# Attention kernel: exponentials times token-major input instead of projected values, W_out W_v applied to the result, and the next g projection moved between two output products

## Chip, cores and metric

The kernel runs on one core of a Trainium2 chip. The metric is the device time of one execution in microseconds (us). Engines: TensorE (PE), VectorE (DVE), ScalarE (ACT), GpSimd (POOL), SyncE (SP, which issues most transfers).

## What is computed

The input x is (32, 256, 32, 32): 32 images (batches) of 1024 tokens with 256 channels. For each image

```python
qkv = einsum('oc,bchw->bohw', w_in, x) + b_in
q, k, v = split(qkv, 3, axis=1)
attn = softmax(q^T k / sqrt(256))        # 1024 x 1024, over the keys
h = v attn^T
out = einsum('oc,bchw->bohw', w_out, h) + b_out + x
```

All in fp32. W_q and W_k are folded into one matrix (at), so that a score is x^T (A x) plus a bias per key (sk); W_out and W_v are folded into wv, so that "values" are already outputs. The bias of v goes into the residual (fb).

## The kernel before, in words

Every fp32 product is made of three products of rounded parts (PASSES, line 234): each operand has a "hi" part, rounded to fp32r, and a "lo" part, the rest. So each projected or exponentiated tile is first rounded by ACT (hi) and then subtracted by DVE or POOL (lo).

A batch has two halves j of 512 query tokens; the 1024 key tokens are 8 tiles kt of 128. Per batch:

- *Projection* (`project`, line 746; 12 tiles in the order of PROJECTIONS, line 60): g tiles (A x, 4 tiles of 128x512, 6 matmuls each) and v tiles (x^T wv, 8 tiles of 128x258, 6 matmuls each; column 256 is the key bias). ACT rounds (`round_proj`, L388 and L393) and copies the key bias (L391); DVE makes the lo part (`split_proj`, L584 and L588).
- *Scores* (`scores`, line 736, L732): per half 8 tiles of 6 matmuls of 512 columns into a ring of four PSUM banks. ACT takes each tile out with its key bias (`take_scores`, L402). DVE runs the maximum over the key tiles in PSUM bank mx (`max_step_of`, L489, L493), then brings the maximum over partitions to all of them (`maximum_everywhere`, L498 to L518, result in PSUM bank mb).
- DVE subtracts the maximum in four chunks of 128x1024 (L570), ACT takes the exponential (L409) and rounds it (L416), POOL makes the lo part (`split_p`, L289) and the sums over the keys (`sum_chunk` L301, `sum_pair` L307).
- *Values* (`values`, line 795, L806): per half 48 matmuls of 512 columns into banks pv0 and pv1, over all keys. e_hi and e_lo exist once, so the rounding of a chunk waits until the values of the half before have read it (pv_done).
- DVE inverts the sums (`divide` steps 0 to 3, L524 to L565) and scales pv into o (`scale_output`, L597); POOL adds the residual (L313); SP stores.
- x of the next batch: SP loads raw (one buffer), ACT rounds it (`round_x`, L374), POOL makes x_lo (`split_x`, L283). x_hi and x_lo exist once.

The order on each engine is written out by hand, and every engine works strictly through its own list; semaphores connect them. PE's order per batch b:

```python
for kt in range(KT): scores(b, 0, kt)
values(b - 1, 1, 1 - par)
for kt in range(KT): scores(b, 1, kt)
values(b, 0, par)
for t in range(PROJ): project(b + 1, 1 - par, t)
```

So the values of half 1 are computed in the next batch. On POOL (line 326): residual of half 0 of the batch before, four splits of exponentials, residual of half 1, first sum, x splits of the next batch, two sums, pair sum; then for half 1 four splits, three sums, pair sum. On DVE (line 677): division for the batch before, half 0; maxima of half 0 (with the scaling in between); maximum everywhere; subtraction; division and scaling of half 1 of the batch before; maxima of half 1; and so on. ACT's mix of exponentials, roundings and projections of half 1 is in ACT_ORDER (line 72).

Of the kernel before, what the change touches and what calls it, by code (L numbers as in the profile page):

```python
# [31 lines left out]
def attention_program(nc, x, w_in, b_in, w_out, b_out, out):  # L32
    B, C, H, W = x.shape
    P = 128
# [13 lines left out]
    VW = C + 2  # L48
    LINE = 512
    VROW = C + LINE // 4  # L50
# [4 lines left out]
    PROJ = GT + KT  # L55
    MAXES = KT - 1
    assert HALVES == 2 and B % 2 == 0 and SCORES % RING == 0 and PROJ % RING == 0


    PROJECTIONS = []  # L60
    for th in range(HALVES):
        PROJECTIONS += [("g", th, cb) for cb in range(CB)]
        PROJECTIONS += [("v", th, kt) for kt in range(KT // HALVES * th, KT // HALVES * (th + 1))]


    SCALES = 4
    DIVIDE = SCALES + CB

    ACT_ORDER = "E0 E1 R0 E2 R1 E3 P0 P1 P2 R2 P3 P4 P5 R3"
    DVE_ORDER = "M0 M1 M2 M3"

    ACT_ORDER_FIRST = "P0 E0 P1 P2 E1 P3 R0 P4 P5 P6 P7 E2 P8 R1 P9 E3 P10 P11 R2 R3"
    DVE_ORDER_FIRST = "M0 P0 M1 P1 P2 M2 P3 P4 P5 M3 P6 P7"

    assert CHUNKS == 4 and CB == 2 and PROJ >= 10

    PROJECTIONS_FIRST = [p for p in PROJECTIONS if p[0] == "g"] + [p for p in PROJECTIONS if p[0] == "v"]  # L80

    def order(text):
        steps = [(step[0], int(step[1:])) for step in text.split()]
        done = sum(kind == "P" for kind, _ in steps)
        return steps + [("P", t) for t in range(done, PROJ)]

    def proj_at(b, r):
        return (PROJ + SCORES) * b + r  # L90

    def score_at(b, j, kt):
        return (PROJ + SCORES) * b + PROJ + KT * j + kt

# [10 lines left out]
    b_out_v = b_out.rearrange("(t p) -> p t", p=P)  # L105

    with ExitStack() as ctx:
# [10 lines left out]
        win = sb("win", [P, 3 * CB, C])  # L118
        wout = sb("wout", [P, CB, C])
# [12 lines left out]
        wv = {p: sb(f"wv_{p}", [P, CB, VROW], F32R) for p in ("hi", "lo")}  # L132
# [10 lines left out]
        v = [{p: sb(f"v{i}_{p}", [P, KT, C], F32R) for p in ("hi", "lo")} for i in range(2)]  # L143
        sk = sb("sk", [P, KT])

        s = [sb(f"s{j}", [P, KT, QH]) for j in range(HALVES)]
        e = {p: sb(f"e_{p}", [P, KT, QH], F32R) for p in ("hi", "lo")}
        dsum2 = sb("dsum2", [P, CHUNK, QH])
        dsum = sb("dsum", [P, QH])
        mx_t = sb("mx_t", [P, QB, SQ])  # L150
# [759 lines left out]
```

## Time and profile before

| | us |
|---|---|
| median of 3 runs | 1772.15 (1772.14 to 1772.81) |
| profiled execution, device time | 1771.84 |
| profiled execution, span from first to last instruction | 1770.0 |
| PE busy | 1764.0 |
| POOL busy | 1440.4 |
| DVE busy | 1384.1 |
| ACT busy | 1177.6 |

The granted TensorE clock is 1.00 over the span. A matmul's busy time in the trace is longer than the distance to the next one, because matmuls overlap; what counts is the distance between starts. Times in a timeline are us from the span's start. A timeline merges like instructions that follow each other (x2, x4) into one row with one duration; a bracket at the end says how long the engine had been idle and what ended that.

### The profile page before, as it was taken

The page shows a single profiled execution, that of the slowest core. Times are in us where ns is not written, and L with a number is a line of the kernel's source. Part 1 is how long each engine was busy: PE and PEld are TensorE (multiplying, and loading weights), DVE is VectorE, ACT ScalarE, POOL GpSimd, SP SyncE. Part 2 cuts the span into 40 slices and gives each one's busy share as a digit, 9 for nine tenths or more (in the row PEclk, how much of TensorE's full clock was granted, in tenths as well). Part 3 has the DMA queues.
Part 4 walks back from the last instruction along what each step waited for, and adds up shares of the span by engine and source line. Part 5 has one row for each costly group of instructions (what it writes and reads, how often), then busy time and mean ns, then how long its engine had stood idle before and what let it go on. Part 6 is the DMA issues. An engine that isn't in the chain of part 4 may idle for free.

```text
span 1770.0 us, 27870 instructions
## 1 busy us (share of the span) xinstructions
PE 1764.0 (100%) x8508; PEld 1490.9 (84%) x8508; DVE 1384.1 (78%) x2570; ACT 1177.6 (67%) x1793; POOL 1440.4 (81%) x645
## 2 busy tenths in 40 slices
PE   9999999999999999999999999999999999999998
PEld 8888888888888888888888888888888888888887
DVE  6877877778877778777787777877778877788778
ACT  5767666666666766767667667666676666666664
POOL 1998777987779877789777897777977779877787
PEclk9999999999999999999999999999999999999999
DMA  2011111011110011110111101101011110111100
GB/s 75 11 39 48 47 41 42 15 45 47 47 36 26 34 47 47 36 41 19 47 47 36 47 12 47 47 36 47 12 47 47 46 37 19 40 47 47 36 24 36
DMA packets 36353, 68.51 MB, mean 39 GB/s; under 512 B 2800, under 2 KB 3184, under 8 KB 36336
## 3 DMA queue, kind: packets, MB, share of 16 engines
q1 hardware_dynamic: 35520, 68.03, 11.1%
q10 hardware_dynamic: 816, 0.27, 0.1%
q8 instruction: 9, 0.15, 0.0%
q14 instruction: 8, 0.07, 0.0%
HBM read 34.74 MB, written 33.55 MB: 39 GB/s over the span
## 4 chain that ended last, share of the span: by engine, by line
PE 98%; POOL 1%; DVE 1%; issue 0%; ACT 0%; POOLq 0%; DVEq 0%
PE ring L732 59%; PE pv L806 38%; POOL e_lo L289 1%; POOL dsum L301 0%; PE ring L768 0%; PE pv L825 0%; PE pv L815 0%; POOL e_lo L294 0%; POOL o L313 0%; DVE s L570 0%; PE ring L851 0%; PE mb L815 0%; POOL dsum L307 0%; ACT e_hi L416 0%; PE ring L856 0%
## 5 line engine op out<-in xcount | busy, mean ns | idle before, releaser
L289 POOL TENSOR_TENSOR e_lo<-s,e_hi 128x1024 fp32r<-128x1024 f32 x254 | 603.7, 2411 | 297.1 <-ACT e_hi L416 297.1
L402 ACT ACTIVATE s<-ring,sk 128x512 f32<-128x512 f32 x512 | 352.6, 691 | 258.4 <-PE ring L732 256.9
L409 ACT ACTIVATE s<-s 128x1024 f32<-128x1024 f32 x256 | 271.2, 1059 | 254.5 <-DVE s L570 250.3
L806 PE MATMUL pv<-e_hi,v_lo 128*128 128x512 f32 x1008 | 392.2, 389 | 0.0
L806 PE MATMUL pv<-e_hi,v_hi 128*128 128x512 f32 x1008 | 392.1, 389 | 0.0
L806 PE MATMUL pv<-e_lo,v_hi 128*128 128x512 f32 x1008 | 392.1, 389 | 0.0
L493 DVE TENSOR_TENSOR mx<-mx,s 128x512 f32<-128x512 f32 x384 | 268.1, 698 | 111.4 <-ACT s L402 105.8
L732 PE MATMUL ring<-x_hi,g_lo 128*128 128x512 f32 x1024 | 315.7, 389 | 0.0
L732 PE MATMUL ring<-x_lo,g_hi 128*128 128x512 f32 x1024 | 315.5, 389 | 0.0
L732 PE MATMUL ring<-x_hi,g_hi 128*128 128x512 f32 x1024 | 315.3, 389 | 0.0
L301 POOL TENSOR_TENSOR dsum<-dsum,s 128x1024 f32<-128x1024 f32 x126 | 304.0, 2412 | 13.8
L570 DVE TENSOR_TENSOR s<-s,mb 128x1024 f32<-128x1024 f32 x256 | 295.7, 1216 | 2.2
L416 ACT CAST e_hi<-s 128x1024 fp32r<-128x1024 f32 x256 | 268.9, 1051 | 0.3
L732 PEld LDWEIGHTS ring<-x_lo,g_hi 128*128 128x128 f32 x1024 | 192.2, 188 | 40.3
L732 PEld LDWEIGHTS ring<-x_hi,g_hi 128*128 128x128 f32 x1024 | 192.2, 188 | 40.2
L806 PEld LDWEIGHTS pv<-e_hi,v_lo 128*128 128x128 f32 x1008 | 189.2, 188 | 39.5 <-POOL e_lo L289 0.2
L806 PEld LDWEIGHTS pv<-e_hi,v_hi 128*128 128x128 f32 x1008 | 189.2, 188 | 39.4
L806 PEld LDWEIGHTS pv<-e_lo,v_hi 128*128 128x128 f32 x1008 | 189.2, 188 | 39.2
L732 PEld LDWEIGHTS ring<-x_hi,g_lo 128*128 128x128 f32 x1024 | 190.1, 188 | 37.7
L584 DVE SCALAR_TENSOR_TENSOR g_lo<-ring,gq,g_hi 128x512 fp32r<-128x512 f32 x128 | 95.9, 751 | 160.2 <-ACT g_hi L388 160.2
L283 POOL TENSOR_TENSOR x_lo<-raw,x_hi 128x1024 fp32r<-128x1024 f32 x64 | 153.3, 2416 | 7.4 <-ACT x_hi L374 7.2
L301 POOL TENSOR_TENSOR dsum<-s 128x1024 f32<-128x1024 f32 x63 | 151.8, 2409 | 0.0
(96 smaller groups left out, 2361.9 us busy)
## 6 DMA issues: line engine op xcount, KB each, us to landing
raw<-in_x SPq DMA_DIRECT2D x64, 512.0 KB, 4.6
out<-o SPq DMA_DIRECT2D x63, 512.0 KB, 2.8
win<-in_L_conv_w_in SPq DMA_DIRECT2D x1, 512.0 KB, 3.7
wout<-in_L_conv_w_out SPq DMA_DIRECT2D x1, 256.0 KB, 6.3
win<-in_L_conv_w_in SPq DMA_DIRECT2D x1, 256.0 KB, 6.5
out<-o SPq DMA_DIRECT2D x1, 256.0 KB, 2.3
out<-o ACTq DMA_DIRECT2D x1, 256.0 KB, 2.7
bv_row<-in_L_conv_b_in SPq DMA_DIRECT2D x1, 128.0 KB, 6.9
```

The lines of the kernel that those rows point to most:

```text
L283: nc.gpsimd.tensor_tensor(xs["lo"][:, :, part], raw[:, :, part], xs["hi"][:, :, part].bitcast(F32), ALU.subtract).then_inc(x_lo, 1)
L289: nc.gpsimd.tensor_tensor(e["lo"][:, part, :], s[j][:, part, :], e["hi"][:, part, :].bitcast(F32), ALU.subtract).then_inc(e_lo, 1)
L301: nc.gpsimd.tensor_tensor(dsum2[:], a, s[j][:, CHUNK * c:CHUNK * (c + 1), :], ALU.add).then_inc(sum_step, 1)
L402: nc.scalar.activation(s[j][:, kt, :], ring[kt % RING][:], ACT.Identity, bias=sk[:, kt:kt + 1]).then_inc(scores_out, 1)
L409: nc.scalar.activation(s[j][:, part, :], s[j][:, part, :], ACT.Exp, scale=SCALE).then_inc(exp_done, 1)
L416: nc.scalar.copy(e["hi"][:, part, :], s[j][:, part, :]).then_inc(e_hi, 1)
L493: nc.vector.tensor_tensor(mx[:], mx[:], s[j][:, kt, :], ALU.max).then_inc(max_step, 1)
L570: nc.vector.tensor_tensor(part, part, mb[:].unsqueeze(1).broadcast_to([P, CHUNK, QH]), ALU.subtract).then_inc(sub_done, 1)
L584: nc.vector.scalar_tensor_tensor(out=g["lo"][:, i, part], in0=ring[t % RING][:], scalar=gq[:, i:i + 1], in1=g["hi"][:, i, part].bitcast(F3 ...
L732: last = nc.tensor.matmul(dst, stationary(a, cb), moving(m_, cb), start=(i == 0), stop=(i == len(steps) - 1))
L806: last = nc.tensor.matmul(pv[ob][:], v[par][a][:, kt, ob * P:(ob + 1) * P], e[m_][:, kt, :], start=(kt == 0 and i == 0), stop=(kt == KT - ...
```

## The change

The value projection is gone. The kernel gets two more input layouts, x token-major (x_tok) and W_out transposed (w_out_t). The exponentials are multiplied with the token-major x (hi and lo, `xt`, two buffers), which gives u = x attn^T (unnormalised) in pv. u is rounded (ACT, `round_u`) and split (DVE, `split_u`), and wv is applied to it by PE (`outputs`, two tiles of 6 matmuls of 512 columns per half) into ring banks; the scaling now reads those. The token-major x is loaded (1 MB per batch, `load_tokens`), rounded by ACT (`round_tokens`), split by POOL (`split_tokens`). The key bias, which came as a column of the v tiles, is now a sum of products on DVE (`key_bias_step`, 8 per batch, token tile times u_row). The g projection of the next batch stands between the outputs of half 1 of the batch before and the values of half 0. Ring banks have fixed slots: g tiles 0 to 3 in banks 0 to 3, outputs of half 0 in banks 0 and 1, of half 1 in banks 2 and 3, scores of half j start at bank 2j.

Core of the diff:

```diff
 # PE (outputs(b - 1, 0) follows the scores of half 0)
-                values(b, 0, par)
-                if not last:
-                    for t in range(PROJ):
-                        project(b + 1, 1 - par, t)
+                    outputs(b - 1, 0)
                     values(b - 1, 1, 1 - par)
                 for kt in range(KT):
                     scores(b, 1, kt)
+                    outputs(b - 1, 1)
+                if not last:
+                    for t in range(GT):
+                        project(b + 1, t)
+                values(b, 0, par)
...
+            def project(b, t):
+                th, i = G_TILES[t]
                 pe.wait_ge(x_lo, HALVES * b + th + 1)
+                if t < CB:
+                    wait(pe, scores_out, SCORES * b - CB + t + 1)
+                else:
+                    wait(pe, scores_out, SCORES * b)
+                    wait(pe, o_scaled, CB * HALVES * (b - 1) + t - RING + 1)
+                product(ring[G_SLOT[t]][:],
+                        lambda a, cb: at[a][:, cb, i * P:(i + 1) * P],
+                        lambda m_, cb: xs[m_][:, cb, th * QH:(th + 1) * QH], CB).then_inc(g_full, 1)
...
+            def outputs(b, j, last=False):
+                h = HALVES * b + j
+                for ob in range(CB):
...
+                        pe.wait_ge(scores_out, scores_of(b + 1, j, RING + ob) + 1)
+                    if ob == 0:
...
+                        pe.wait_ge(u_hi, CB * (h + 1))
+                        pe.wait_ge(u_lo, CB * (h + 1))
+                    product(ring[OUT_SLOT[1 if last else j][ob]][:],
+                            lambda a, cb: wv[a][:, cb, ob * P:(ob + 1) * P],
+                            lambda m_, cb: u[m_][:, cb, :], CB).then_inc(out_full, 1)
 # DVE
+            def key_bias_step(b, kt, home=tok):
+                dve.wait_ge(tok_loaded, 16 * (b + 1))
+                wait(dve, sk_step, KT * b + kt)
+                nc.vector.scalar_tensor_tensor(
+                    out=products[:], in0=home[:, kt, :], scalar=1.0, in1=u_row[:],
+                    op0=ALU.mult, op1=ALU.mult, accum_out=sk_sum[:, kt:kt + 1]).then_inc(sk_step, 1)
...
             def batch(b, par, first=False, last=False):
                 if not first:
+                    denominators(h - 2)
                 for kt in range(1, KT):
                     max_step_of(b, 0, kt)
                 maximum_everywhere(h)
+                if not first:
+                    for ob in range(CB):
+                        scale_output(b - 1, 0, ob)
                 for c in range(CHUNKS):
                     subtract_max(h, 0, c)
                 if not first:
+                    denominators(h - 1)
                 for kt in range(1, KT):
                     max_step_of(b, 1, kt)
+                    if not first and kt <= CB:
+                        split_u(h - 1, kt - 1)
+                    if not last and kt >= KT // 2:
+                        for n in range(2):
+                            key_bias_step(b + 1, 2 * (kt - KT // 2) + n)
+                if not last:
+                    key_bias(b + 1, 1 - par)
                 maximum_everywhere(h + 1)
+                if not first:
+                    for ob in range(CB):
+                        scale_output(b - 1, 1, ob)
+                if not last:
+                    for t in range(GT):
+                        split_g(b + 1, t)
+                for c in range(CHUNKS):
+                    subtract_max(h + 1, 1, c)
...
+                    for cb in range(CB):
+                        split_u(h, cb)
 # POOL, batch
+                split_tokens(b, par, tok_first if first else tok)
                 if not first:
                     add_residual(b - 1, 0, 1 - par)
                 for c in range(1 if first else 0, CHUNKS):
                     split_p(h, 0, c)
+                if not last:
+                    split_x(b + 1, 0)
+                for c in range(1, CHUNKS):
+                    sum_chunk(h, 0, c)
+                    if c == 2 and not last:
+                        split_x(b + 1, 1)
+                sum_pair(h)
                 if not first:
                     add_residual(b - 1, 1, 1 - par)
 # ACT, batch, half 1 (the exponentials of half 0 and three of their roundings come before)
                 for kt in range(early, KT):
+                    take_scores(b, 1, kt, par)
+                    if not first and kt < CB:
+                        round_u(h - 1, kt)
+                    if not first and kt == CB:
+                        round_p(h, 0, CHUNKS - 1)
+                    if not last and kt == RING:
+                        round_x(b + 1, 0)
                 if not last:
+                    round_x(b + 1, 1)
+                    for t in range(GT):
+                        round_g(b + 1, t)
+                    for th in range(HALVES):
+                        round_tokens(b + 1, 1 - par, th)
 # SP
             def batch(b):
                 store(b - 1, 0)
                 load(b + 1)
+                sp.wait_ge(xt_lo, HALVES * (b + 1))
+                load_tokens(b + 1)
                 store(b - 1, 1)
```

After the four g roundings and two token roundings, ACT does the exponentials of half 1, each rounding one chunk behind, and then `round_u(h, 0)` and `round_u(h, 1)`. The first batch has its own order (token x of batch 0 loads into the unused buffer of the scores of half 1; wv is made while the scores of half 0 run), and at the end `outputs_tail` applies wv to the last half in steps as its u parts become ready.

## Rows read from the trace of the kernel before

**Rows 1.** The page's first part: busy time of each engine

```profile
PE 1764.0 (100%) x8508; PEld 1490.9 (84%) x8508; DVE 1384.1 (78%) x2570; ACT 1177.6 (67%) x1793; POOL 1440.4 (81%) x645
```

**Rows 2.** The page's fourth part: the chain that ended last, by line

```profile
PE ring L732 59%; PE pv L806 38%; POOL e_lo L289 1%; POOL dsum L301 0%; PE ring L768 0%; PE pv L825 0%; PE pv L815 0%; POOL e_lo L294 0%; POOL o L313 0%; DVE s L570 0%; PE ring L851 0%; PE mb L815 0%; POOL dsum L307 0%; ACT e_hi L416 0%; PE ring L856 0%
```

**Rows 3.** Timeline of PE, one batch from the middle: start, duration, operation, count

```profile
876.84 0.62 PE L732 MATMUL ring<-x_hi,at_lo 128*128 128x512 f32 x2
...
879.55 0.40 PE L732 MATMUL ring<-wv_hi,x_lo 128*128 128x258 f32 x2
...
882.43 0.63 PE L732 MATMUL ring<-x_hi,at_lo 128*128 128x512 f32 x2
...
888.05 0.63 PE L732 MATMUL ring<-x_hi,g_lo 128*128 128x512 f32 x2
...
909.84 0.62 PE L732 MATMUL ring<-x_hi,g_lo 128*128 128x512 f32 x2
```

**Rows 4.** Timeline of PE: the first score matmuls of batches 1 and 31

```profile
66.60 0.62 PE L732 MATMUL ring<-x_hi,g_lo 128*128 128x512 f32 x2
...
1709.45 0.63 PE L732 MATMUL ring<-x_hi,g_lo 128*128 128x512 f32 x2
```

**Rows 5.** Groups by line and form: count, busy time, mean ns, idle before

```profile
L289 POOL TENSOR_TENSOR e_lo<-s,e_hi 128x1024 fp32r<-128x1024 f32 x254 | 603.7, 2411 | 297.1 <-ACT e_hi L416 297.1
...
L283 POOL TENSOR_TENSOR x_lo<-raw,x_hi 128x1024 fp32r<-128x1024 f32 x64 | 153.3, 2416 | 7.4 <-ACT x_hi L374 7.2
...
L391 ACT ACTIVATE sk<-ring,cqk 128x1 f32<-128x1 f32 x256 | 70.0, 274 | 20.6 <-PE ring L732 19.0
...
L393 ACT CAST v_hi<-ring 128x256 fp32r<-128x256 f32 x256 | 97.0, 379 | 0.0
...
L588 DVE TENSOR_TENSOR v_lo<-ring,v_hi 128x256 fp32r<-128x256 f32 x256 | 108.0, 422 | 52.9 <-ACT v_hi L393 52.8
...
L584 DVE SCALAR_TENSOR_TENSOR g_lo<-ring,gq,g_hi 128x512 fp32r<-128x512 f32 x128 | 95.9, 751 | 160.2 <-ACT g_hi L388 160.2
```

**Rows 6.** Timeline of ACT, the same batch: first score tile, exponentials, rounding

```profile
889.63 0.69 ACT L402 ACTIVATE s<-ring,sk 128x512 f32<-128x512 f32 x1 [0.86 <-PE ring L732]
...
905.82 2.19 ACT L409 ACTIVATE s<-s 128x1024 f32<-128x1024 f32 x2 [3.90 <-DVE s L570]
...
907.92 1.03 ACT L416 CAST e_hi<-s 128x1024 fp32r<-128x1024 f32 x1
```

**Rows 7.** Timeline of DVE, the same batch: last maximum to scaling

```profile
899.97 0.70 DVE L493 TENSOR_TENSOR mx<-mx,s 128x512 f32<-128x512 f32 x1 [0.66 <-ACT s L402]
...
900.70 0.72 DVE L498 STREAM_TRANSPOSE mx_t<-mx 128x512 f32<-128x512 f32 x1
...
904.56 4.62 DVE L570 TENSOR_TENSOR s<-s,mb 128x1024 f32<-128x1024 f32 x4
...
909.09 0.71 DVE L524 STREAM_TRANSPOSE dsum_t<-dsum 128x512 f32<-128x512 f32 x1
...
913.27 1.29 DVE L597 TENSOR_TENSOR o<-pv,rb 128x512 f32<-128x512 f32 x2
```

**Rows 8.** Timeline of POOL, the same batch: the exponentials' splits

```profile
909.03 9.50 POOL L289 TENSOR_TENSOR e_lo<-s,e_hi 128x1024 fp32r<-128x1024 f32 x4 [8.80 <-ACT e_hi L416]
```

**Rows 9.** Timeline of DVE and POOL in the first 50 us

```profile
16.77 0.68 DVE L644 TENSOR_TENSOR wb<-wout,bv_row 128x512 f32<-128x512 f32 x1
...
42.31 1.23 DVE L576 TENSOR_TENSOR e_lo<-s,e_hi 128x1024 fp32r<-128x1024 f32 x1
...
44.47 7.14 POOL L289 TENSOR_TENSOR e_lo<-s,e_hi 128x1024 fp32r<-128x1024 f32 x3 [30.83 <-ACT e_hi L416]
```

**Rows 10.** Timeline of PE in the first 10 us: matmuls of 128 columns

```profile
1.00 4.04 PE L825 MATMUL pv<-ones 128*128 128x128 f32 x18 [1.00 <-POOL ones L316]
...
6.61 1.05 PE L815 MATMUL mx<-bin,win 128*128 128x128 f32 x8
```

**Rows 11.** The page's sixth part: DMA issues, KB, us to landing

```profile
raw<-in_x SPq DMA_DIRECT2D x64, 512.0 KB, 4.6
```

More of the change, by code:

```diff
@@ L54, in attention_program, with score_slot, scores_of @@
     GT = HALVES * CB
-    PROJ = GT + KT
     MAXES = KT - 1
[L57 to L93, printed above, removed]
+    assert HALVES == 2 and B % 2 == 0 and CHUNKS == 4 and CB == 2 and RING == 4 and KT == 8
+    G_TILES = [(th, cb) for th in range(HALVES) for cb in range(CB)]
+    G_SLOT = (0, 1, 2, 3)
+    OUT_SLOT = ((0, 1), (2, 3))
+    def score_slot(j, kt):
+        return (CB * j + kt) % RING
+    def scores_of(b, j, kt):
+        return SCORES * b + KT * j + kt
     def wait(eng, sem, count):
@@ L396, in take_scores, with round_u @@
+            def round_u(h, cb, banks=pv):
+                act.wait_ge(pv_done, CHUNKS * (h + 1))
+                wait(act, out_full, CB * h)
+                nc.scalar.copy(u["hi"][:, cb, :], banks[cb][:]).then_inc(u_hi, 1)
+            def take_scores(b, j, kt, par):
                 if kt == 0:
@@ L709, in batch @@
                     spread_rden(h + 1)
+                    for cb in range(CB):
+                        split_u(h + 1, cb, ring)
                     for ob in range(CB):
@@ L713, in batch @@
                 else:
-                    for kind, n in order(DVE_ORDER_FIRST if first else DVE_ORDER):
-                        if kind == "M":
-                            subtract_max(h + 1, 1, n)
-                        else:
-                            split_proj(b + 1, 1 - par, n)
+                    for cb in range(CB):
+                        split_u(h, cb)
             batch(0, 0, first=True)
@@ L786, in values_tail @@
                         denominators(0)
+                    if kt == 2 * CHUNK - 1:
+                        outputs(b, 0, last=True)
                 pe.wait_ge(e_lo, CHUNKS * (HALVES * b + 2) + 1)
@@ L793, in values_tail @@
                         denominators(1)
+                outputs_tail(HALVES * b + 1)
             def values(b, j, par):
@@ L875, in batch @@
                     scores(b, 1, kt)
+                if first:
+                    pe.wait_ge(wv_ready, CB)
+                else:
+                    outputs(b - 1, 1)
+                if not last:
+                    for t in range(GT):
+                        project(b + 1, t)
                 values(b, 0, par)
-                if not last:
-                    for t in range(PROJ):
-                        project(b + 1, 1 - par, t)
             batch(0, 0, first=True)
```

380 lines of the change are left out of this document (204 added, 176 removed).

## The prediction, made before the changed kernel was run

> **What bounds the kernel now.** I read the engines' totals first: TensorE (PE) is busy for the whole span, POOL 81%, VectorE (DVE) 78%, ScalarE (ACT) 67% [rows 1]. A busy share alone doesn't prove a bound, so next the chain that ended last: 59% of the span goes to the score and projection matmuls of L732 and 38% to the value matmuls of L806 [rows 2]. Then PE's timeline through one batch, for the price of a matmul and for gaps [rows 3]. From the first score matmul at 888.05 to 909.84 there are 96 matmuls of 512 columns: 0.227 us each. The 24 matmuls of 258 columns between 879.55 and 882.43 take 0.120 us each. There is no gap between them. One period lasts (1709.45 - 66.60)/30 = 54.76 us, over the thirty batches 1 to 30 [rows 4]; start and end take 66.6 and 60.6 us of the span of 1770.0. All other engines wait for PE. So a change pays by what it takes off PE's 54.76 us, and costs as soon as PE has to wait.
>
> **PE's own work.** Removed per batch: 8 value projections of 6 matmuls, 48 x 0.120 = 5.76 us. Added: two output products per half, 24 matmuls of 512 columns, 24 x 0.227 = 5.44 us; they have the shape of the existing products, so I use that row. Scores, values and the four g projections keep their count. PE's sum is 54.76 - 5.76 + 5.44 = 54.44 us: 0.32 us less per batch, 10 us in all, 0.6%. That is all there is to win.
>
> **The other engines, as sums.** ACT loses eight bias copies and eight value roundings, 8 x (0.274 + 0.379) = 5.2 us, and gains two token roundings of about 1.03 (the size of the cast of [rows 6]) and four u roundings of 0.69: 4.9. DVE loses 8 x 0.422 = 3.4 and gains four u splits of about 0.69, a small addition and eight key-bias steps. POOL gains two token splits of 2.42, the size of x_lo, so 45.0 + 4.8 = 49.8 us of a period of 54.4 [rows 1, 5]. As sums all this fits. Whether it fits in order is what decides.
>
> **Where PE has to wait.** I set t = 0 at a batch's first score matmul. The new order on PE: scores of half 0 to 10.9; outputs of half 0 of the batch before to 13.6; its values of half 1 to 24.5; scores of half 1 to 35.4; outputs of half 1 to 38.1; g tiles 0 and 1 to 40.8; g tiles 2 and 3; values of half 0. G tile 2 is the new meeting point. It needs the second half of the next x split by POOL, and its bank emptied by the scaling of the outputs just made (o_scaled). In the old order the projections came after the values of half 0, 10.9 us later, and no output shared their banks.
>
> *POOL's way there.* The scores' last maximum ends 12.6 after the half began (900.67 against 888.05), the maximum is everywhere 3.86 later (900.70 to 904.56), two scalings of outputs now come in front of the subtraction, 1.2 (the pair takes 1.29, less the overlap with the next instruction), subtraction to exponential 1.26, to the first rounding 2.10, to POOL 1.11 [rows 6 to 8]: POOL starts splitting exponentials at 22.2. Three chunks at 2.38 (9.50 over 4) end at 29.3. The fourth is rounded only after three score tiles of half 1 and both u roundings, so it runs from 30.5 to 32.9. Then x half 0 (its rounding on ACT, after the fifth score tile, is done at 33.0), two additions, x half 1, 2.4 each: 42.9. PE would be there at 40.8.
>
> *DVE's way there.* Score tile 1 of half 1 is out of its bank at 24.5 + 1.36 + 1.58 + 0.69 = 28.1. The subtraction (four in 4.62) ends at 22.4 and the division of half 1 (4.18, 909.09 to 913.27 [rows 7]) at 26.5, so DVE is free for it. From there DVE has no pause: first maximum 1.28, two u splits 1.38, six maxima of 0.70, eight key-bias steps, the small addition 0.15, maximum everywhere 3.86, first scaling 0.65; back-to-back instructions overlap by about 0.6 in all. Without the key-bias steps the last maximum still waits for tile 7, so the earliest is 24.5 + 12.6 + 3.86 + 0.65 = 41.6. With them it depends on their price.
>
> **The price of a key-bias step.** It multiplies two SBUF operands (tok and u_row, 128x256) and writes a sum. The two instructions of the trace with two SBUF operands on DVE took 0.68 for 512 elements and 1.23 for 1024 [rows 9], so 0.41 for 256; the scalar form adds 0.07 (0.751 for 512 [rows 5]), the wait for the step before 0.03 (900.67 to 900.70 [rows 7]): 0.5. That is the lower end; a step run alone can't cost more than the same form at 512, 0.75. But both ran while POOL was idle, in one idle stretch of 30.83 us [rows 9]. Each other instruction of DVE in a batch of this kernel has at most one tensor input in SBUF (the maxima accumulate in a PSUM bank, subtraction, g split and scaling each read one), and POOL reads SBUF almost without pause from t = 22 on. So no row shows two SBUF operands on DVE beside a POOL instruction. The upper end is that the two exclude each other: a step waits for POOL's instruction in flight and POOL's next one waits for the step. I take the upper end. No row weighs the two, so this is a judgement: the nearest row in kind (two SBUF operands) was alone, and the nearest in company (one operand) doesn't use what would be shared. Both ends stay in the range.
>
> The Trainium skill (SBUF — State Buffer, Who interferes with whom) states that a VectorE instruction with two SBUF inputs contends with a GpSimd instruction that reads SBUF, and that the second to issue is blocked until the first is done. No run here shows it yet; by that rule the sum is the upper one.
>
> Upper end worked out: the first step slips in at 33.0 ahead of x half 0. The next six each wait for one POOL instruction: x half 0, two additions, x half 1, the third addition (5 x 2.41) and the half-width pair addition (about 1.25). POOL then waits itself, for the scaled outputs, and the eighth step is free. 33.0 + 12.05 + 1.25 + 8 x 0.53 = 50.5; addition, maximum and scaling 4.7: 55.2, and PE starts at 55.3 or 55.4 instead of 40.8. At the lower end 28.2 + 1.28 + 1.38 + 4.2 + 4.0 + 0.15 + 3.86 + 0.65 - 0.6 = 43.1, PE 43.2.
>
> **What the moves do to the queues.** Behind g tile 2 on PE stand everything else of the batch and the next batch's scores, so its wait is paid in full; nothing later on PE waits for the same things. Behind the key-bias steps on DVE stand the last maxima, the maximum and the scaling that releases PE. On POOL the residual addition of half 1 now waits for the scaled outputs too, after the pair addition: no one needs POOL until the next exponentials are rounded, after the values of half 0. On SP the token load (1 MB per batch, new) stands behind a store and the two x halves and waits for the token split, done near t = 18; issued at about 21.7, it comes after two x halves of which one half megabyte lands 4.6 after issue [rows 11], so it lands between 29 and 35. The first key-bias step wants it at 32.9: at worst 2 us more per period, 60 us in all, inside the range below. Only the store of half 1 stands behind it, and that is not ready before.
>
> **The clock.** A wait of 14.6 us on PE is longer than any in this trace. What the lower level costs is in the warm-up: 18 matmuls of 128 columns in 4.04 us, 0.21 apart, against 0.11 for eight of that size later [rows 10]: 1.2 instead of 2.4 GHz, a loss of about 1.8 us (18 x 0.10). I add 1.8 per period; without a fall it is 0, and I keep both ends. For the wait of 2.4 us I add nothing.
>
> **Sum.** Period: 55.4 + two g tiles 2.72 + values 10.9 + 1.8 = 70.8; thirty of them 2124. Start: batch 0 sheds 16 value projections (16 x 0.72 = 11.5), but the g tiles of batch 1 now wait for POOL's queue (three chunks, x half 0, two additions, x half 1: 7 x 2.41 = 17) and for steps in it: 66.6 becomes 75, with ends 66 and 82. End: 60.6, three output products (8.2) and rounding, splitting and last matmuls of the fourth (2.3): 71. Span 2270. The profiled execution took 1771.84 for its span of 1770.0, and the median is 1772.15, so I add 2.1: **2272 us**.
>
> **Rivals.**
> - *No conflict between DVE and POOL.* For it: no row shows one. Then g tile 2 starts at 43.2, bound by DVE and POOL together: period 56.8, 30 x 56.8 + 73 + 71 + 2 = 1850. If the steps cost less POOL still gives 42.9, 1838; if 0.75 each, 1910. Chance 0.30.
> - *A sharing, not a blocking:* both slow down while they overlap. Steps of about 1.0 put g tile 2 at 47, period 60.8, 1970; longer POOL instructions push that to 2150. Chance 0.11.
> - *Not slower.* If the o_scaled wait and x's second half both arrive before 40.8, PE never waits, the period is 54.44 and 67 + 1633 + 71 + 2 = 1773; with a shorter start 1766. The place is g tile 2, the point 40.8. Against it: DVE can't be there before 41.6 even with free steps, and POOL not before 22.2 + 8 x 2.38 = 41.2 even if no chunk waits. Chance 0.05.
>
> The Trainium skill (Vector Engine (DVE) Microarchitecture Reference, Points that are easy to get wrong) states that this kind of instruction with two non-bf16 SBUF sources runs at half throughput. The nearest row, 0.68 for 512, is of another instruction and shows no halving. By the rule a step would take about 0.27 more, an estimate, and the sum some 60 us more.
>
> **How the numbers follow.** Blocking 0.52, none 0.30, sharing 0.11, not slower 0.05, rest 0.02. The forecast is the likeliest, blocking, whose own range is 2215 (no clock loss) to 2320 (longer steps). The range must reach down to no conflict, so 1838 to 2320; the cases that it leaves out are not slower, and the far edges. About 0.2% is what a measurement of this kernel can tell from no change; slower by more has 0.95, within it 0.03, faster 0.02.
>
> **What would show it.** PE: matmuls of 512 columns 0.227 apart, and one idle stretch per batch ahead of g tile 2, 14.6 us (2.4 without conflict), released by DVE's scaling. The granted clock below 1 after it. DVE: the key-bias group at a mean near 2.5 us instead of 0.5, or idle in front of it; POOL's instructions near 2.4, with gaps of a step. Token splits at 2.42. I'm wrong if g tile 2 starts on time, if the key-bias group has a mean near 0.5 beside a busy POOL, or if PE's main wait ends on a DMA or on an exponential's split.

## Result and profile after

The changed kernel takes 2224.41 us (median of 4 runs, 2223.64 to 2225.39), the kernel before 1772.14: a ratio of 1.2552 with an interval of [1.253, 1.2574]. It is 452 us slower. The forecast was 2272, 48 too high, and the range of 1838 to 2320 holds it.

The page of the changed kernel: busy time of each engine, the granted clock in 40 slices, the chain by engine.

```profile
PE 1829.7 (82%) x7732; PEld 1498.5 (67%) x7732; DVE 1757.8 (79%) x2987; ACT 1175.0 (53%) x1473; POOL 1607.6 (72%) x706
...
PEclk9988899888998889988899888998889988899889
...
PE 49%; DVE 23%; issue 19%; ACT 5%; DVEq 1%; POOL 1%; DMA 0%; ACTq 0%; SPq 0%; POOLq 0%
```

PE has fallen from 100% to 82% [rows 1], and no other engine is full: the time is lost in waiting. The chain, almost all PE before [rows 2], now runs a quarter of the span through DVE. DVE's busy time has grown by 374 us, though it shed the 256 lo parts of the values. PE's grew by 66 with fewer matmuls, which points to the clock.

PE's timeline gives the period by the same two points as [rows 4]: the first score matmuls of batches 1 and 31.

```profile
75.05 0.62 PE L788 MATMUL ring<-x_hi,g_lo 128*128 128x512 f32 x2
...
2150.87 0.61 PE L788 MATMUL ring<-x_hi,g_lo 128*128 128x512 f32 x2
```

(2150.87 - 75.05)/30 = 69.19 us, against 54.76; the start is 75.05, the end 2221.8 - 2150.87 = 70.9. Nearly all of the loss is in the period: 30 x 14.43 = 433. In one batch from the middle (its first score is at 1045.0) PE's timeline shows the place: last matmuls of g tile 1, g tiles 2 and 3, the first value matmul.

```profile
1085.35 0.61 PE L788 MATMUL ring<-x_hi,at_hi 128*128 128x512 f32 x2
1099.08 1.22 PE L788 MATMUL ring<-x_hi,at_lo 128*128 128x512 f32 x2 [13.11 <-DVE o L637]
1100.10 1.05 PE L788 MATMUL ring<-x_lo,at_hi 128*128 128x512 f32 x2
1100.95 1.05 PE L788 MATMUL ring<-x_hi,at_hi 128*128 128x512 f32 x2
1101.81 0.82 PE L788 MATMUL ring<-x_hi,at_lo 128*128 128x512 f32 x2
1102.47 0.63 PE L788 MATMUL ring<-x_lo,at_hi 128*128 128x512 f32 x2
1102.93 0.62 PE L788 MATMUL ring<-x_hi,at_hi 128*128 128x512 f32 x2
1103.39 0.39 PE L903 MATMUL pv<-e_hi,xt_lo 128*128 128x512 f32 x1
```

G tile 2 waits 13.11 us for DVE's scaling. The 12 matmuls then take 1103.39 - 1099.08 = 4.31 from start to start, instead of 12 x 0.227 = 2.72: rows of two matmuls lie 1.02 and then 0.85 apart at first and 0.46 at the end. Over all 30 batches the same difference of starts is 4.27 to 5.29, 4.87 in the mean. Over 1099 to 1104 the stretches view puts the granted clock at 0.68, over 1104 to 1113 at 1.00, so between the two levels of 1.2 and 2.4 GHz. In the view of all waits this one counts 30 times, 12.3 us in the mean (engine and tile that waited, who ended it; total, times, longest):

```profile
PE ring L788 <- DVE o L637: 370.0, 30, 13.7
```

What DVE and POOL do meanwhile, from their timelines:

```profile
1079.45 0.43 DVE L618 SCALAR_TENSOR_TENSOR products<-tok,u_row 128x256 f32<-128x256 f32 x1
...
1079.92 2.52 DVE L618 SCALAR_TENSOR_TENSOR products<-tok,u_row 128x256 f32<-128x256 f32 x1
...
1082.97 2.00 DVE L618 SCALAR_TENSOR_TENSOR products<-tok,u_row 128x256 f32<-128x256 f32 x1
...
1092.97 0.87 DVE L618 SCALAR_TENSOR_TENSOR products<-tok,u_row 128x256 f32<-128x256 f32 x1
...
1093.88 0.43 DVE L618 SCALAR_TENSOR_TENSOR products<-tok,u_row 128x256 f32<-128x256 f32 x1
...
1094.35 0.23 DVE L624 TENSOR_SCALAR sk<-sk_sum,cqk 128x8 f32<-128x8 f32 x1
...
1098.33 1.29 DVE L637 TENSOR_TENSOR o<-ring,rb 128x512 f32<-128x512 f32 x2
```

```profile
1079.55 2.61 POOL L285 TENSOR_TENSOR x_lo<-raw,x_hi 128x1024 fp32r<-128x1024 f32 x1
1082.11 2.57 POOL L311 TENSOR_TENSOR dsum<-s 128x1024 f32<-128x1024 f32 x1
...
1092.23 1.32 POOL L317 TENSOR_TENSOR dsum<-dsum 128x512 f32<-128x512 f32 x1
```

The first step begins at 1079.45, just where POOL passes from its last split of exponentials to x_lo, and takes 0.43. The second begins at 1079.92, inside POOL's x_lo (1079.55 to 2.61 later), and ends at 1082.44, just after it; the third ends at 1084.97, just after the first addition. One step ends behind each POOL instruction, up to the pair addition; the last, with POOL idle, again takes 0.43. The trace gives the same over all batches: 195 of the 256 steps begin with more than 0.15 us of a POOL instruction still to come, and each of them, whether 0.15 or 2.32 us are left, ends 0.28 to 0.29 us after that instruction's end. So DVE waits, and doesn't merely slow down. The groups by form have the steps of the loop, those of batch 0, where POOL still waits for its first exponentials, the small addition, and POOL's x_lo:

```profile
L618 DVE SCALAR_TENSOR_TENSOR products<-tok,u_row 128x256 f32<-128x256 f32 x248 | 408.4, 1647 | 4.7
...
L618 DVE SCALAR_TENSOR_TENSOR products<-s,u_row 128x256 f32<-128x256 f32 x8 | 3.4, 425 | 0.7
...
L624 DVE TENSOR_SCALAR sk<-sk_sum,cqk 128x8 f32<-128x8 f32 x32 | 9.6, 299 | 1.1
...
L285 POOL TENSOR_TENSOR x_lo<-raw,x_hi 128x1024 fp32r<-128x1024 f32 x63 | 158.1, 2510 | 13.4 <-DVE x_lo L664 8.7 <-ACT x_hi L381 4.7
```

POOL's x_lo, the last row, lies beside the steps and rises only from 2.416 [rows 5] to 2.510: a step has to wait for nearly a whole POOL instruction, while POOL's next one loses about 0.1 to the step.

### The profile page after: what moved, and what is told of

Its sections match the earlier page's. It is cut to its first block, busy times and chain, and to the rows that moved or that the text cites. A ratio compares the mean times of both kernels' runs of the same rounds, so it can differ in the third digit from the quotient of the medians.

```text
span 2221.8 us, 27258 instructions
## 1 busy us (share of the span) xinstructions
PE 1829.7 (82%) x7732; PEld 1498.5 (67%) x7732; DVE 1757.8 (79%) x2987; ACT 1175.0 (53%) x1473; POOL 1607.6 (72%) x706
## 4 chain that ended last, share of the span: by engine, by line
PE 49%; DVE 23%; issue 19%; ACT 5%; DVEq 1%; POOL 1%; DMA 0%; ACTq 0%; SPq 0%; POOLq 0%
PE ring L788 25%; PE pv L903 23%; DVE products L618 8%; DVE mx L520 4%; ACT s L415 2%; DVE s L597 2%; DVE o L637 2%; ACT s L422 2%; DVE m L539 2%; DVE mx_t L525 1%; DVE mb L527 1%; DVE mb L536 1%; DVE mx L516 1%; ACT x_hi L381 1%; ACT e_hi L429 1%
## 5 line engine op out<-in xcount | busy, mean ns | idle before, releaser
L788 PE MATMUL ring<-x_hi,at_lo 128*128 128x512 f32 x252 | 109.3, 524 | 382.0 <-DVE o L637 370.0
L618 DVE SCALAR_TENSOR_TENSOR products<-tok,u_row 128x256 f32<-128x256 f32 x248 | 408.4, 1647 | 4.7
L400 ACT ACTIVATE g_hi<-ring,gq 128x512 fp32r<-128x512 f32 x128 | 88.0, 688 | 588.5 <-PE ring L788 585.8
L903 PE MATMUL pv<-e_hi,xt_lo 128*128 128x512 f32 x1008 | 394.6, 391 | 0.0
L903 PE MATMUL pv<-e_lo,xt_hi 128*128 128x512 f32 x1008 | 393.7, 391 | 0.0
L903 PE MATMUL pv<-e_hi,xt_hi 128*128 128x512 f32 x1008 | 392.7, 390 | 0.0
L788 PEld LDWEIGHTS ring<-x_hi,at_lo 128*128 128x128 f32 x252 | 60.0, 254 | 407.0 <-DVE o L637 382.7
L323 POOL TENSOR_TENSOR o<-o,res 128x1024 f32<-128x1024 f32 x63 | 150.7, 2392 | 218.8 <-DVE o L637 218.5
L629 DVE TENSOR_TENSOR u_lo<-pv,u_hi 128x512 fp32r<-128x512 f32 x126 | 83.5, 684 | 203.8 <-ACT u_hi L406 203.8
```

The lines of the kernel that those rows point to most:

```text
L323: nc.gpsimd.tensor_tensor(o[j][:], o[j][:], res[par][:, :, j * QH:(j + 1) * QH], ALU.add).then_inc(o_ready, 1)
L400: nc.scalar.activation(g["hi"][:, i, th * QH:(th + 1) * QH], ring[G_SLOT[t]][:], ACT.Identity, bias=gq[:, i:i + 1]).then_inc(g_hi, 1)
L618: nc.vector.scalar_tensor_tensor(out=products[:], in0=home[:, kt, :], scalar=1.0, in1=u_row[:], op0=ALU.mult, op1=ALU.mult, accum_out=sk_s ...
L788: last = nc.tensor.matmul(dst, stationary(a, cb), moving(m_, cb), start=(i == 0), stop=(i == len(steps) - 1))
L903: last = nc.tensor.matmul(pv[ob][:], xt[par][a][:, kt, ob * P:(ob + 1) * P], e[m_][:, kt, :], start=(kt == 0 and i == 0), stop=(kt == KT - ...
```

## Experiments

The theory: DVE and POOL exclude each other whenever a DVE instruction reads two SBUF operands, and this wait, with the clock that falls behind it, is the loss. The rivals: the steps are slow by themselves; the new place of the g tiles costs it, whatever the steps take; the slow matmuls have another cause than the wait. Runs whose time has no ratio beside it were measured once.

**One operand in PSUM.** u_row is copied once per batch into a PSUM bank (mb) that is free then; the steps read it there. The next two runs add one move of order each: both outputs of half 1 scaled before the maximum everywhere, then POOL's split of the second half of x one addition earlier.

```diff
+                nc.vector.tensor_copy(mb[:, C:2 * C], u_row[:]).then_inc(row_copied, 1)
...
-                    out=products[:], in0=home[:, kt, :], scalar=1.0, in1=u_row[:],
+                    out=products[:], in0=home[:, kt, :], scalar=1.0, in1=mb[:, C:2 * C] if row is None else row,
...
 # the second run, DVE: the outputs of half 1 first
-                maximum_everywhere(h + 1)
...
                     scale_output(b - 1, 1, ob)
+                maximum_everywhere(h + 1)
...
 # the third run, POOL
-                    if c == 2 and not last:
+                    if c == 1 and not last:
                         split_x(b + 1, 1)
```

> The key-bias steps read u_row from a PSUM bank (one extra copy of 128x256 per batch), so each has one SBUF operand. Theory (two SBUF operands on DVE and POOL exclude each other): a step falls from a mean of 1.65 us to about 0.43, g tile 2 of the next batch starts about 2.4 us late instead of 13, the period falls from 69.2 to about 56.8 and the time to 1840 to 1860; the granted clock stays at 1. Rival (the steps are long for another reason, such as the read-out of the sum or waiting for the step before): the mean stays near 1.65 and the time near 2224.

> As the run before, and the scaling of the outputs of half 1 stands ahead of the maximum of half 1 on DVE. Theory (without the conflict both DVE's scaling and POOL's split of the second x half hold g tile 2 back, POOL alone up to 42.9 us after the batch's first score): PE now waits for POOL's x_lo, about 2.0 us per batch, period near 56.4, time 1825 to 1845. Rival (only DVE holds it back): no wait, period 54.4, time 1765 to 1790.

> As the run before, and POOL splits the second x half ahead of the second addition. Theory: x_lo is done at about 40.4 us, g tile 2 is due at 40.8, so PE no longer waits; period 54.4 to 54.8, time 1770 to 1795 (the start is some 6 us longer than in the kernel before, the end 10). Rival (another late input shows up, the tokens' load or the exponentials' splits): period over 55.5, time over 1810.

Measured: 1987.2, 1885.23 and 1831.27 us (the last with a ratio of 1.0329 [1.0315, 1.0343] to the kernel before). In the first, the groups by form and the timeline of PE show:

```profile
L624 DVE SCALAR_TENSOR_TENSOR products<-tok,mb 128x256 f32<-128x256 f32 x248 | 103.5, 417 | 8.4
...
L630 DVE TENSOR_SCALAR sk<-sk_sum,cqk 128x8 f32<-128x8 f32 x32 | 58.6, 1832 | 1.1
```

```profile
915.74 1.22 PE L796 MATMUL ring<-x_hi,at_lo 128*128 128x512 f32 x2 [4.07 <-DVE o L643]
```

A step beside POOL now takes 0.417, as it does alone. So the steps were not slow by themselves, and 237 us go with one operand's home. But the small addition of 8 elements takes 1.83 in the mean instead of 0.30: it had come after the conflict, with POOL idle, and now it meets POOL in an instruction: 31 of the 32 begin inside one of POOL's additions and end 0.03 us after it. PE still waits 138.0 us in 30 waits. The second run moves PE's wait to POOL's x_lo (87.3 us in 33), the third brings it back to the scaling (28.7 in 14); each move shows what is late next. None of the three times is in its theory's range: they are 127, 40 and 36 us above the upper values of 1860, 1845 and 1795, and the third lies on its rival's side of 1810. The theories had left out the small addition, and the clock: in the first run the 12 matmuls behind the wait take 4.94 in the mean, where the clock was expected to stay at 1.

**The same conflict in the kernel before.** The running maximum is kept in SBUF instead of PSUM, so that its 384 instructions have two SBUF operands (the first maximum of a half and the transposition behind the last use the same tile).

```diff
-                    nc.vector.tensor_tensor(mx[:], mx[:], s[j][:, kt, :], ALU.max).then_inc(max_step, 1)
+                    nc.vector.tensor_tensor(mxs[:], mxs[:], s[j][:, kt, :], ALU.max).then_inc(max_step, 1)
```

> The kernel before, with the running maximum in SBUF instead of a PSUM bank, so that the 12 maximum steps per batch read two SBUF operands; nothing else. Theory (the conflict is a property of the operands, not of the key-bias step): those steps that meet a POOL instruction wait for it, their mean grows from 0.70 us to 1.3 or more, and the time by more than 1%. Rival: mean 0.70 and time 1772, as before.

Measured: 2126.87 us. The groups by form, first of the kernel before, then of this run:

```profile
L493 DVE TENSOR_TENSOR mx<-mx,s 128x512 f32<-128x512 f32 x384 | 268.1, 698 | 111.4 <-ACT s L402 105.8
```

```profile
L494 DVE TENSOR_TENSOR mxs<-mxs,s 128x512 f32<-128x512 f32 x384 | 680.5, 1772 | 15.1 <-ACT s L403 3.0
...
L284 POOL TENSOR_TENSOR x_lo<-raw,x_hi 128x1024 fp32r<-128x1024 f32 x64 | 181.1, 2849 | 7.3 <-ACT x_hi L375 7.3
```

The mean was 698 ns with the maximum in PSUM and is 1772 now; 238 of the 384 begin with more than 0.15 us of a POOL instruction to come, and each ends 0.55 to 0.56 us after it. Nothing of the change is in this kernel, so the conflict does not hang on the change's order or on the accumulating form of the step.

**The clock.** PE is given work to do in its wait.

```diff
                     for t in range(GT):
+                        if t == CB and not first:
+                            for n in range(48):
+                                nc.tensor.matmul(pv[0][:], wv["hi"][:, 0, 0:P], u["hi"][:, 0, :],
+                                                 start=True, stop=True)
                         project(b + 1, t)
```

> The changed kernel, with 48 matmuls of 512 columns in TensorE's wait ahead of g tile 2 in each batch; they write a value bank that the next values overwrite, and nothing reads them. At 0.227 us each they take 10.9 of the mean wait of 12.3. Theory (the wait lowers the granted clock, and the 12 matmuls of g tiles 2 and 3 pay 1.76 us for it): the 12 run 0.227 apart, and the time falls by up to 30 x 1.76 = 53 to about 2172. Rival (the slow matmuls come from something other than the wait, such as the operands of g tile 2 arriving late): they stay slow and the time stays at 2224.

Measured: 2181.42 us, 43 less with 48 more matmuls a batch. Two of its batches, by PE's timeline:

```profile
1011.99 0.74 PE L788 MATMUL ring<-x_hi,at_lo 128*128 128x512 f32 x2 [0.90 <-DVE o L637]
1012.57 0.63 PE L788 MATMUL ring<-x_lo,at_hi 128*128 128x512 f32 x2
...
1080.03 0.73 PE L788 MATMUL ring<-x_hi,at_lo 128*128 128x512 f32 x2 [2.42 <-DVE o L637]
...
1081.67 1.05 PE L788 MATMUL ring<-x_hi,at_lo 128*128 128x512 f32 x2
```

Behind a wait of 0.90 the pace stays; behind 2.42 it still falls, a little later. The differences of starts over all batches show 10 of 30 with a fall, each with 2.19 us or more of wait left; the other 20 take 2.85 to 2.90 for the 12 matmuls, though five of these have 2.19 to 2.37 us of wait. So it is the wait that lowers the clock, but near 2.3 us its length alone doesn't say in which batch. What is lost behind the wait in the changed kernel is 30 x (4.87 - 2.72) = 64 us, more than the 53 of the expectation, which went by 1.76 a batch instead of 2.15; 0.13 of the 2.15 follows even a wait that leaves the clock at 1.00 (2.85 instead of 2.72). Of the 64, 43 come back.

**Both operands in PSUM, and the rest of the loss.** The constant of the small addition is read from PSUM as well. Of the four runs, the first keeps the change's own order. The second has the two moves of order of above. The third has them too, and in batch 0 PE does the values before the g tiles. The fourth adds POOL's second split of x directly after the first.

```diff
+                nc.vector.tensor_copy(mb[:, P:P + 1], cqk[:]).then_inc(cqk_copied, 1)
...
-                nc.vector.tensor_scalar(out=sk[par][:], in0=sk_sum[:], scalar1=cqk[:, 0:1], scalar2=None,
-                                        op0=ALU.add).then_inc(sk_ready, 1)
+                nc.vector.tensor_tensor(sk[par][:], sk_sum[:], mb[:, P:P + 1].broadcast_to([P, KT]),
+                                        ALU.add).then_inc(sk_ready, 1)
...
 # the third and fourth, PE
+                if first:
+                    values(b, 0, par)
                 if not last:
                     for t in range(GT):
                         project(b + 1, t)
-                values(b, 0, par)
+                if not first:
+                    values(b, 0, par)
...
 # the fourth, POOL
                     split_x(b + 1, 0)
+                    split_x(b + 1, 1)
                 for c in range(1, CHUNKS):
                     sum_chunk(h, 0, c)
-                    if c == 1 and not last:
-                        split_x(b + 1, 1)
```

> The changed kernel in its own order, with u_row and the constant of the key-bias addition read from a PSUM bank, so that no instruction of VectorE in the loop reads or writes SBUF alone. This is the prediction's no-conflict case. Theory (the eight steps and the small addition together make the whole conflict): the addition falls from 1.83 us in the run with only u_row moved to about 0.3, g tile 2 starts near 43.2 after the batch's first score, TensorE's wait is about 2.4 us, and the time is 1850, or up to 1903 if the clock falls after each wait. Rival (the addition waits for the step before it and not for POOL): it stays at 1.8 us and the time at 1987.

> As the last, with both outputs of half 1 scaled before the maximum everywhere, and the second half of the next x split by POOL one addition earlier. Theory (three things made the wait, the conflict, the scaling behind the maximum, the split behind the additions): no wait of TensorE ahead of g tile 2, a period near 54.44 us, 75 + 30 x 54.44 + 71 + 2 = 1781. Rival (what is left of the wait in the run with the constant still in SBUF, 1831, is not the addition): about 1831.

> As the last, and TensorE does the values of half 0 of batch 0 before the g tiles of batch 1, since batch 0 has no outputs before them and waits 9.6 + 2.0 us for POOL's split of x. Theory (the longer start is that wait): the first score of batch 1 starts at about 75 - 11.6 = 63, and the time is about 1769, which is faster than the kernel before (1772) by 0.2%. Rival (POOL's queue only moves the wait behind the values): the start stays near 75 and the time is that of the last run.

> As the run with the first values earlier, and POOL splits the second half of the next x directly after the first half, ahead of all additions. Theory (what is left per batch, 0.5 us of period, is TensorE waiting 0.75 us in every second batch for that split): no wait, a period of 54.44 instead of 54.93, and 30 x 0.49 = 15 us less than 1786: about 1771. Rival (POOL itself sets the period, by its own sum of work and pauses): the wait moves to another of its results and the time stays at 1786.

Measured: 1932.08 us; 1788.28 (ratio 1.009 [1.0076, 1.0103]); 1786.21 (1.0078 [1.0064, 1.0092]); 1776.76 (1.0024 [1.0015, 1.0034]).

The first is above both values of its theory, 1850 and 1903. Its small addition falls to 0.163, by the groups by form:

```profile
L635 DVE TENSOR_TENSOR sk<-sk_sum,mb 128x8 f32<-128x8 f32 x32 | 5.2, 163 | 1.1
```

G tile 2 starts, by PE's timeline of two batches that follow each other,

```profile
888.63 0.89 PE L803 MATMUL ring<-x_hi,at_lo 128*128 128x512 f32 x2 [2.34 <-DVE o L648]
889.32 1.05 PE L803 MATMUL ring<-x_lo,at_hi 128*128 128x512 f32 x2
...
948.78 1.22 PE L803 MATMUL ring<-x_hi,at_lo 128*128 128x512 f32 x2 [3.83 <-DVE o L648]
```

in one batch 43.3 us after its first score (845.3), as worked out, and in the next 1.5 later. DVE's timeline shows where the 1.5 begin, near the start of the second of these batches (its first score is at 904.0):

```profile
909.51 0.71 DVE L553 STREAM_TRANSPOSE dsum_t<-dsum 128x512 f32<-128x512 f32 x1 [2.40 <-issue]
```

DVE stands idle for 2.40 us with no wait that the profile shows, and ahead of it no engine is late. The view of waits has such a pause 14 times, 32.3 us, each in the first batch of a pass of the loop, which holds two batches; the changed kernel has it too (32.4 us), the kernel before does not. What DVE waits for there stays open. Both waits of PE, short as they are, lower the clock: in the first of them the clock over 888 to 893 is 0.66, and the 12 matmuls take 4.45; over all batches they take 4.76 in the mean. The period is 59.62 (first scores at 71.16 and 1859.71): 54.44, a gap of 3.15, and 2.04 of clock. The second run is 7 us above its theory (1781) and far from its rival (1831). One instruction of DVE in the loop still has its only operand and its result in SBUF, the transposition of dsum; it takes 0.704, and 0.706 in the kernel before.

The fourth has, over 29 periods, by PE's timeline,

```profile
121.49 0.62 PE L802 MATMUL ring<-x_hi,g_lo 128*128 128x512 f32 x2
...
1704.72 0.61 PE L802 MATMUL ring<-x_hi,g_lo 128*128 128x512 f32 x2
```

54.59 us: PE's own sum of 54.44 almost reached, and under the 54.76 of before. Yet the run is 6 us above the expected 1771, and 4.7 us slower than the kernel before. Batch 2 starts as early as before (66.60 + 54.76 = 121.4), so the end explains that: 1775.6 - 1704.72 = 70.9, against 60.6. The last half's result has to go through wv after its values, and that cannot be hidden behind another batch. 10.3 us at the end outweigh what 30 periods can win, 30 x 0.32 = 9.6.

The third run won 2 us where 12 were expected. The first score of batch 1 starts at 57.77 instead of 69.63, but its fifth tile then waits 6.7 us for ScalarE, whose list has the exponentials of half 1 in front of it. One more run, on top of the fourth, took these score tiles out first, and rounded and split u earlier in batch 0:

```diff
 # ACT, batch 0, ahead of the exponentials of half 1 (four more between them)
+                    for kt in range(RING):
+                        take_scores(1, 0, kt, 1)
```

> As the last, and in batch 0 alone ScalarE takes the first eight score tiles of batch 1 out of their banks ahead of and between its exponentials, and rounds u earlier. Theory (TensorE's wait of 6.7 us in the fifth score tile of batch 1 is ScalarE's queue): that wait and the 1.8 us of lower clock behind it go, and the time is about 8 us under the last run, 1763, which is faster than the kernel before by 0.5%. Rival (the exponentials of half 1 come later by what the score tiles take, and TensorE waits for them instead): the time of the last run.

Measured: 1778.92 us (1.004 [1.0026, 1.0054]). That is the rival's time and not the expected 1763. The wait of 6.7 is gone, and one of 5.47 for ScalarE stands behind the scores of the next half instead, ahead of the outputs; it ends on a score tile and not, as the rival had it, on an exponential. This order only moved PE's wait for ScalarE.

**The placement.** PE does the values of half 0 before the g tiles again. First in the changed kernel, with the conflict and with nothing else moved; then without any conflict and with the lists of DVE and ScalarE fitted to it (subtraction and u before the splitting of g, exponentials and u before its rounding; no scaling and no split of x moved).

```diff
+                values(b, 0, par)
                 if not last:
                     for t in range(GT):
                         project(b + 1, t)
-                values(b, 0, par)
```

> The changed kernel with the placement alone undone: the values of half 0 stand between the outputs of half 1 and the g tiles again, and the conflict between VectorE and POOL stays. Theory (half 0's values cover 10.9 us of the wait): g tile 2 is asked for at 38.1 + 10.9 + 2.7 = 51.7 after the batch's first score and is released at about 54, so the wait is near 2.3 us, the period 57 to 58.5 with or without the loss of clock, and with the start at 63 the time is 1840 to 1890. Rival (VectorE's steps now hold up its own later work, the subtraction and the next half's maxima, which stand behind the splitting of g): a period of 60 to 65, another wait on TensorE in the next half, and 1940 to 2090. If the placement has no part in it, 2224.

> The run without any conflict (1932), with TensorE's values of half 0 between the outputs of half 1 and the g tiles again, and this time the queues fitted to it: VectorE subtracts and splits u before it splits g, ScalarE does most of the exponentials and u before it rounds g. No scaling and no split of x is moved. Theory (without the conflict, what the new placement costs is the wait ahead of g tile 2 and its clock, because 10.9 us of cover are gone; the 6.7 us wait of the run with values first was the queue, not the placement): g tile 2 is asked for at 51.7 and released near 43.7, no wait per batch, a period of 54.44, and 1770 to 1785, some 150 below 1932. Rival (VectorE's and ScalarE's own sums of work leave no room, and the wait moves to the g splits in front of the next scores): 1850 or more.

Measured: 2129.74 and 1784.68 us (the second 1.0072 [1.0055, 1.0089]). In the first, the two waits of one batch by PE's timeline:

```profile
1070.93 1.22 PE L788 MATMUL ring<-x_hi,g_lo 128*128 128x512 f32 x2 [6.67 <-ACT s L415]
...
1120.45 0.73 PE L788 MATMUL ring<-x_hi,at_lo 128*128 128x512 f32 x2 [0.89 <-DVE o L637]
```

The wait ahead of g tile 2 shrinks to 0.89 here, and to 1.6 in the mean of 30 batches; near 2.3 was worked out. But another wait comes in its place in the next scores: their fifth tile waits 6.67 for ScalarE (31 waits for ScalarE in all, 203.4 us), and the clock behind it is 0.50 from 1070.9 to 1074. So the theory's 1840 to 1890 failed. This is the rival's way, a wait in the next half, and 40 us above the rival's upper value. It doesn't price the placement with the conflict alone, since the lists were made for the new place. The last run held its theory: 147 us under the 1932 of the same kernel in the new place, with PE's largest wait in the loop 0.7. So what is left of the loss without the conflict belongs to the new place with the lists as they stood: the old place with fitted lists (1784.68) or the new one with two moves of order (1788.28) takes nearly all of it away.

| | g tiles before the values of half 0 | after them |
|---|---|---|
| conflict | 2224.41 | 2129.74, lists not fitted |
| none | 1932.08 | 1784.68, lists fitted |

## Why the prediction came out as it did

The mechanism that the forecast was built on held in kind: the conflict of DVE and POOL in the key-bias steps, PE's wait ahead of g tile 2, its release by DVE's scaling, the lower clock after it. That the steps would be blocked, and not free, was a judgement, as the prediction says; no row of the kernel before weighed the two. The price that it put on POOL's side was too high (below, the period). The conflict's removal alone, in the order of the change, gives back 2224 - 1932 = 292 of the 452 us; of the other 160, 30 x 2.04 = 61 are lost in the slow matmuls behind the wait, 30 x 3.15 = 95 are the gap that is left, and 15 a longer start (71.2) and end; 10 are won by PE's shorter sum.

- *PE's sum* of 54.44: 54.59 was reached, with no wait over 0.15 us ahead of g tile 2.
- *Start and end*, 75 and 71: 75.05 and 70.9.
- *Lost clock*, 1.8 per period: 2.15 (4.87 - 2.72). The warm-up's 18 matmuls were the only row there was.
- *The period*, 70.8: 69.19, which is 30 x 1.6 = 48 us and all of the difference. The term that was mis-sized is DVE's way: g tile 2 starts at 53.3 in the mean (38.1 + 2.72 + a gap of 12.5) instead of 55.4; the clock takes 0.35 of that back. What failed in it is the price of "POOL's next one waits for the step", 8 x 0.53 in series with POOL's instructions. POOL's instructions follow each other at 2.52 in this stretch (mean of 31 batches) against 2.41 in the run with both operands in PSUM: a step delays POOL by some 0.1, not by 0.53. So it is 14.9 us from the first step to the small addition, instead of 17.5. The first step offsets 0.7 of this: it comes at 33.7 in the mean, 32.9 and 34.3 by turns, instead of 33.0, and the later ones are those with DVE's pause of over 2 us.
- *The mean of the step group*, "near 2.5": 1.65. That contradicts the prediction's own count, in which two of eight steps are free and one waits for half an instruction, and the maxima that stand between the pairs of steps take up part of the waits. The wait of PE, 14.6, was 12.3 in the mean of 30.
- *The rival without conflict*, 1850: the kernel that realizes it takes 1932. The step that failed is "for the wait of 2.4 us I add nothing": waits of 2.3 to 3.9 cost 2.04 in clock, 61 us in all. And g tile 2 comes at 43.3, as worked out, only in every second batch; the others have DVE's pause. The small addition, costed at 0.15 in both cases, was left out as a conflict of its own.
- *The rival of sharing*, 1970 to 2150: the steps that meet a POOL instruction end at a fixed 0.28 us after it, however early they begin, and x_lo stays at 2.510. That is blocking.
- *Not slower*, 1773: the reasons against it were right for this order (with both operands in PSUM POOL's second split ends at 42.9 and DVE releases at 43.3, both behind 40.8; the prediction's own terms for POOL, 32.9 + 4 x 2.4, add up to 42.5 and not to its 42.9). With three moves of order and two operands in PSUM the changed kernel takes 1776.8.

The Trainium skill (SBUF — State Buffer, Who interferes with whom) states the two-operand rule that gives the upper end, which the forecast took. The trace agrees: steps of 0.43 us become 2.0 to 2.5 beside POOL, and the maximum's 0.698 becomes 1.772. The same section of the Trainium skill names tensor_scalar among the instructions that can contend for the pair of ports that VectorE and GpSimd share; the 1.83 of the small addition agrees with that, and the prediction passed it over.

The half throughput for two non-bf16 SBUF sources that the Trainium skill states (Vector Engine (DVE) Microarchitecture Reference, Points that are easy to get wrong) is not seen: a step takes 0.425 alone with two SBUF operands, and 0.417 with one.

## What to carry to other kernels

Before an operation is given to DVE beside a busy POOL, count its SBUF operands: with two, a step of 0.4 us here took up to 2.5, a whole POOL instruction and more, and an operand kept in a free PSUM bank avoided it. When PE loses its cover, price a short wait with the clock behind it, and look for what comes next on every list: here the conflict, the scaling and the split of x each stood behind the one before. A change that saves 0.3 us a period has to be set against what it adds to an end that nothing covers.

## What the runs showed of the hardware

- An addition of 128x8 with its data and its constant in SBUF takes 1.83 us in the mean beside POOL (0.23 in the batch shown, where POOL was idle), and 0.163 with the constant in PSUM. Whether it is the constant as a second SBUF operand or the form of the instruction was not tried.
- The granted clock behind PE's wait ahead of g tile 2, in the loops of these runs: after waits of up to 1.05 us it stayed at 1.00. After 1.98 to 2.42 us it fell in some batches and not in others: in 1 of 16 at 1.98 to 1.99 and in 9 of 14 at 2.02 to 2.09 (the second and third run with u_row in PSUM), in 15 of 16 at 2.32 to 2.35 (both operands in PSUM). After 2.5 or more it fell each time. Against 2.72, the 12 matmuls lose up to 1.74 us after 2.34, up to 2.57 after 3.6 to 3.9, and no more than that after 13.
- A DVE instruction with two SBUF operands that begins inside a POOL instruction ends at a fixed time after it: 0.28 us for the step, which takes 0.42 alone, 0.55 for the maximum, which takes 0.70.
- POOL pays less than DVE: its three additions and two splits beside the steps take 2.36 to 2.61 us in the batch shown, against 2.41. With the maximum in SBUF, in the kernel before, its x_lo rises from 2.416 in the mean to 2.849.
